# Softmax attention scores: from 96-row bfloat16 stacks to two-part float32r rows in pairs of 64-row tiles, in eight units

### What is the reference?

```python
# second layer, attention: 16 query heads, 4 key heads, head width 16
q = (x @ Wq + bq).reshape(B, N, 16, 16)        # four query heads share one key head
k = (x @ Wk + bk).reshape(B, N, 4, 16)
v = (x @ Wv + bv).reshape(B, N, 4, 16)
scores = einsum('bghnd,bhsd->bghns', q, k)     # 1024 x 1024 for each of 16 heads
attn = softmax(scores / HEAD_DIM ** 0.5, axis=-1)
out = einsum('bghns,bhsd->bghnd', attn, v).reshape(B, N, 256) @ Wo + bo
```

### What was edited?

q and k are split into two float32r parts instead of three bfloat16 parts, and three products of parts (48 rows, 50 with the two rows of the negated maximum) give a score. The stack is held twice, in rows 0 to 49 and 64 to 113; in k's upper copy lie the keys 512 to 1023, in its lower one the keys 0 to 511. Two products, one for each half of the keys, go one behind the other to the two 64-row tiles and to different banks. The attention is walked in eight units (key head by half of the queries). An `s` item is now 128 + 128 keys by 512 queries, as many scores as before; an `mx` item is a pair that takes two of three banks (4, 5, 6); `av` has bank 7 alone. Maxima of units 0 and 1 (64 reductions of 128x512) lie in the feed-forward part, where 76 lay before, and each unit from 0 to 5 holds the 32 of the unit two ahead. `w2` of the feed-forward part moves from banks 6 and 7 to the ring of banks 0 to 3. VectorE's splitting takes one instruction where it took three. The scratch tensors and the query stacks in memory are float32 now, with six loads of 128 KB for each of eight units (it was six for each of four groups).

```diff
-BF16 = mybir.dt.bfloat16
+F32R = mybir.dt.float32r
...
+NU = 2 * KV
+SLOTS = 6
 MX_START = 10
-MX_END = 8
-MX_AHEAD = 12
-KSTACK = 99
+KROWS = 3 * HD
+KSTACK = KROWS + 2
...
-    def maxima(g):
-        return [("mx", g, n, j) for n in range(GR * NT) for j in range(2)]
+    def maxima(u):
+        return [("mx", u, n) for n in range(GR * TT)]
 
     ff = feed_forward_order()
     pieces = [i for i, key in enumerate(ff) if key[0] in ("h0", "h", "w20", "w2p", "w2")]
-    start, end = pieces[MX_START], pieces[-MX_END]
+    start, middle = pieces[MX_START], pieces[len(pieces) // 2 + MX_START // 2]
     o.extend(ff[:start])
-    merge(ff[start:end], maxima(0))
-
-    o.extend(ff[end:end + 2] + [("mt", 0)])
-    second = maxima(1)
-    merge(ff[end + 2:], second[:MX_AHEAD])
+    merge(ff[start:middle], maxima(0))
+    o.extend(ff[middle:middle + 2] + [("mt", 0)])
+    merge(ff[middle + 2:], maxima(1))
+
     main = []
-    for g in range(KV):
-        for c in range(NT):
+    for u in range(NU):
+        for c in range(TT):
             for h in range(GR):
-                main.append(("s", g, c, h))
-                if g and c == 0 and h in (1, 2):
-                    main.append(("ot", g - 1, h - 1))
-                if g and (c, h) == (1, 0):
-                    main.append(("tr", g - 1))
-                if c and h in (2 if c == 1 else 1, 3):
-                    main.append(("av", g, c - 1, h // 2 if c > 1 else h - 2))
-        main.extend([("av", g, NT - 1, 0), ("av", g, NT - 1, 1)])
+                main.append(("s", u, c, h))
+                last = (u, c - 1) if c else (u - 1, TT - 1)
+                if last[0] >= 0 and h in (1, 3):
+                    main.append(("av", *last, h // 2))
+                if u and (c, h) == (0, 3):
+                    main.append(("ot", u - 1))
+                if u and (c, h) == (1, 1):
+                    main.append(("tr", u - 1))
     at = 0
-    for g in range(KV - 1):
-
-        end = main.index(("s", g, NT - 1, 0))
-        merge(main[at:end], maxima(g + 1) if g else second[MX_AHEAD:])
-        o.extend(main[end:end + 2] + [("mt", g + 1)])
-        at = end + 2
-    o.extend(main[at:] + [("ot", KV - 1, 0), ("ot", KV - 1, 1)])
-    o.append(("tr", KV - 1))
+    for u in range(NU - 1):
+
+        end = main.index(("s", u, TT - 1, 2))
+        o.extend(main[at:at + 3] + [("mt", u + 1)])
+        merge(main[at + 3:end], maxima(u + 2) if u + 2 < NU else [])
+        at = end
+    o.extend(main[at:] + [("av", NU - 1, TT - 1, 0), ("av", NU - 1, TT - 1, 1), ("ot", NU - 1), ("tr", NU - 1)])
...
             elif k == "mx":
-                subs = [(key, [4 + key[3]])]
-            elif k == "mt":
-                subs = [(key, [4])]
+                subs = [(key + (r,), [MX_BANKS[(m + r) % 3]]) for r in range(2)]
+                m += 2
+            elif k in ("mt", "tr"):
+                subs = [(key, [MX_BANKS[m % 3]])]
+                m += 1
             elif k == "s":
                 subs = [(key, [0, 1] if key[3] % 2 == 0 else [2, 3])]
             elif k == "av":
-                subs = [(("ot", key[1]), [6, 7])] if key[2:] == (0, 0) else []
-            elif k == "tr":
-                subs = [(key + (j,), [6 + j]) for j in range(2)]
-            elif k == "h0":
-                subs = [(("h",) + key[1:], [n % 4])]
+                subs = [(("ot", key[1]), [7])] if key[2:] == (0, 0) else []
+            elif k in ("h0", "w20"):
+                subs = [(("h" if k == "h0" else "w2",) + key[1:], [n % 4])]
                 n += 1
-            elif k == "w20":
-                subs = [(("w2",) + key[1:], [6 + key[2] % 2])]
...
+        q_own = sb("q_own", [P, 4, GR, HALF], F32R)
+
+        q_buf = [q_own[:, i] for i in range(4)] + [r4_view(f"q_late{i}", [P, GR, HALF], 2048 * i)[:] for i in range(2)]
+        k_stack = sb("k_stack", [P, KV, HALF], F32R)
...
+            def fill_queries(b, u):
+
+                g, j = u // 2, u % 2
+                for r in range(2):
+                    for i, part in enumerate((0, 1, 0)):
+                        row = 64 * r + HD * i
+                        sp.dma_start(q_buf[u % SLOTS][row:row + HD].bitcast(F32),
+                                     q_dram[part, 64 * g:64 * g + 64, j * HALF:(j + 1) * HALF].rearrange("(h d) n -> d h n", d=HD))\
+                            .then_inc(S[f"qs{u % SLOTS}"], 16)
...
                         if k == "pq":
-                            src, bias, parts, left_over = src, bq[:, key[2]:key[2] + 1], [q_parts[:, j, key[2], cut] for j in range(3)], rest[:, i % 2, :]
+                            bias, parts = bq[:, key[2]:key[2] + 1], [q_parts[:, j, key[2], cut] for j in range(2)]
                         else:
-                            src, bias, parts, left_over = src[0:64], bk, [k_parts[:, j, cut] for j in range(3)], rest[0:64, i % 2, :]
+                            src, bias, parts = src[0:64], bk, [k_parts[:, j, cut] for j in range(2)]
                         dve.wait_ge(S["part1"], at(b, "part1", i + 1))
-                        v.scalar_tensor_tensor(left_over, src, bias, parts[0], ALU.add, ALU.subtract).then_inc(S["rest1"], 1)
-                        dve.wait_ge(S["rest1"], at(b, "rest1", i + 1))
-                        v.tensor_copy(parts[1], left_over).then_inc(S["part2"], 1)
-                        dve.wait_ge(S["part2"], at(b, "part2", i + 1))
-                        v.tensor_tensor(parts[2], left_over, parts[1], ALU.subtract).then_inc(S["parts"], 1)
+                        v.scalar_tensor_tensor(parts[1], src, bias, parts[0].bitcast(F32), ALU.add, ALU.subtract).then_inc(S["parts"], 1)
                     elif k == "pv":
                         h = key[1]
                         (src,) = full(dve, b, key)
@@ -995,36 +1010,34 @@
                                         bv_row[:, :].rearrange("p (k d) -> p k d", k=KV).unsqueeze(1).to_broadcast([P, TT, KV, HD]),
                                         ALU.add).then_inc(S["v1"], 1)
                     elif k == "mx":
-                        _, g, n, j = key
-                        (src,) = full(dve, b, key)
-                        if g and (n, j) == (0, 0):
-
-                            dve.wait_ge(S["nm"], at(b, "nm", g))
-                        v.tensor_reduce(neg2[:, n, j:j + 1], src, AX.X, ALU.max, negate=True).then_inc(S["mx"], 1)
-                        if (n, j) == (GR * NT - 1, 1):
-                            dve.wait_ge(S["mx"], at(b, "mx", 2 * (g + 1) * GR * NT))
+                        _, u, n = key
+                        if u and n == 0:
+
+                            dve.wait_ge(S["nm"], at(b, "nm", u))
+                        for r in range(2):
+                            (src,) = full(dve, b, key + (r,))
+                            v.tensor_reduce(neg2[:, n, r:r + 1], src, AX.X, ALU.max, negate=True).then_inc(S["mx"], 1)
+                        if n == GR * TT - 1:
+                            dve.wait_ge(S["mx"], at(b, "mx", 2 * (u + 1) * GR * TT))
                             v.tensor_tensor(neg[:], neg2[:, :, 0], neg2[:, :, 1], ALU.min).then_inc(S["nm"], 1)
                     elif k == "mt":
-                        g = key[1]
+                        u = key[1]
                         (src,) = full(dve, b, key)
-                        m_rest1, m_rest2 = m_rest[:, 0, :], m_rest[:, 1, :]
-                        dve.wait_ge(S["mt1"], at(b, "mt1", g + 1))
-                        v.tensor_tensor(m_rest1, src[0:32, 0:P], m_parts[:, 0, :], ALU.subtract).then_inc(S["mt_r"], 1)
-                        dve.wait_ge(S["mt_r"], at(b, "mt_r", g + 1))
-                        v.tensor_copy(m_parts[:, 1, :], m_rest1).then_inc(S["mt2"], 1)
-                        dve.wait_ge(S["mt2"], at(b, "mt2", g + 1))
-                        v.tensor_tensor(m_parts[:, 2, :], m_rest1, m_parts[:, 1, :], ALU.subtract).then_inc(S["m_parts"], 1)
+                        dve.wait_ge(S["mt1"], at(b, "mt1", u + 1))
+                        v.tensor_tensor(m_parts[:, 1, :], src[0:GR * TT, 0:P], m_parts[:, 0, :].bitcast(F32), ALU.subtract).then_inc(S["m_parts"], 1)
...
                     elif k == "mx":
 
-                        _, g, n, j = key
-                        h, t = n // NT, n % NT
-                        if (n, j) == (0, 0):
-                            if g == 0:
+                        _, u, n = key
+                        h, t = n // TT, n % TT
+                        slot = u % SLOTS
+                        if n == 0:
+                            if u == 0:
                                 pe.wait_ge(S["ks"], at(b, "ks", 96))
-                            pe.wait_ge(S[f"qs{g % 3}"], at(b, f"qs{g % 3}", 96 * (g // 3 + 1)))
-                        take(pe, b, key)
-                        mm(bank[plan[key][0][0]], q_buf[g % 3][0:96, h, t * P:(t + 1) * P],
-                           k_stack[0:96, g, j * HALF:(j + 1) * HALF], start=True, stop=True).then_inc(fills(key), 1)
```

(113 more changed lines are left out.)

95 lines of the change are left out of this document (40 added, 55 removed).

### What did one profiled run look like?

One profiled execution on the slowest core, in us unless ns is written; L12 is line 12 of the kernel. 1 busy time (PEld: TensorE's weight loads), 2 busy tenths in 40 slices (PEclk: granted clock), 3 DMA queues, 4 the chain that ended last, 5 costly groups with the idle time before them and its releaser, 6 DMA issues.

```text
span 7686.0 us, 116641 instructions
## 1 busy us (share of the span) xinstructions
PE 6975.0 (91%) x32960; PEld 3408.3 (44%) x32960; DVE 5291.2 (69%) x11353; ACT 3683.1 (48%) x4935; POOL 1174.7 (15%) x1680
## 2 busy tenths in 40 slices
PE   7798998989999899998999989999899998999988
PEld 5245263452634426354363543535435363452633
DVE  5757678576685757857578575775757767576674
ACT  3353635546354463544545445354454544536345
POOL 1012021120201202012020120201202011020211
PEclk9899999999999999999999999999999999999999
DMA  1101001010100101001010010100101001010010
GB/s 41 31 7 33 6 23 22 7 33 11 27 11 7 33 11 28 11 7 33 11 28 11 7 37 7 28 11 7 37 7 28 11 7 37 7 30 8 7 37 7
DMA packets 109212, 144.49 MB, mean 19 GB/s; under 512 B 25216, under 2 KB 61056, under 8 KB 108544
## 3 DMA queue, kind: packets, MB, share of 16 engines
q1 hardware_dynamic: 108544, 136.32, 8.6%
HBM read 86.43 MB, written 48.23 MB: 18 GB/s over the span
## 4 chain that ended last, share of the span: by engine, by line
PE 46%; issue 26%; DVE 14%; POOL 7%; ACT 5%; DMA 1%; DVEq 1%; SPq 0%; POOLq 0%; ACTq 0%
PE banks L1087 12%; PE bank L1269 11%; DVE neg L1003 8%; PE bank L1241 8%; PE bank L1087 6%; PE banks L1256 5%; POOL r L654 3%; ACT r L773 3%; PE banks L1094 2%; POOL ln_s L638 1%; PE bank L1301 1%; DVE ln_x L866 1%; POOL xs L643 1%; POOL xf L648 1%; POOL ln_s L636 1%
## 5 line engine op out<-in xcount | busy, mean ns | idle before, releaser
L1003 DVE TENSOR_REDUCE neg<-bank 128x1 f32<-128x512 f32 x4096 | 2608.3, 685 | 602.0 <-PE bank L1241 591.2
L773 ACT ACTIVATE r<-banks 128x1024 f32<-128x1024 f32 x2048 | 2017.9, 1026 | 1169.7 <-PE banks L1256 1164.8
L1241 PE MATMUL bank<-k_stack,q_stack 96*128 96x512 bf16 x3072 | 1119.8, 393 | 288.3 <-DVE neg L1003 106.9
L1269 PE MATMUL bank<-r,v_aug 128*32 128x512 f32 x8192 | 1084.4, 604 | 15.4 <-ACT r L773 15.4
L1256 PE MATMUL banks<-q_stack,k_stack 99*128 99x512 bf16 x3072 | 909.4, 386 | 50.5 <-ACT r L773 38.2
L1241 PEld LDWEIGHTS bank<-k_stack,q_stack 96*128 96x128 bf16 x3072 | 271.6, 97 | 1368.2 <-DVE neg L1003 1148.6
L636 POOL TENSOR_TENSOR ln_s<-ln_s,cols 128x1 f32<-128x1 f32 x512 | 130.1, 254 | 4403.8 <-DVE ln_s L872 4403.8
L1087 PE MATMUL bank<-r 128*128 128x130 f32 (+1 forms) x3072 | 570.6, 312 | 13.2 <-DVE r L921 12.3
L1288 PE MATMUL banks<-r_a,w_f 128*128 128x512 f32 x1024 | 530.5, 623 | 29.9 <-DVE r L1050 29.5
L1301 PE MATMUL bank<-w_f,r 128*128 128x256 f32 x2048 | 520.4, 379 | 12.6 <-ACT r L688 12.6
L1087 PE MATMUL banks<-r_b,w_in 128*128 128x512 f32 x1024 | 490.6, 624 | 16.8 <-ACT r_b L700 11.9
(11 more groups left out here) (148 smaller groups left out, 8778.6 us busy)
## 6 DMA issues: line engine op xcount, KB each, us to landing
q_stack<-q_scratch SPq DMA_DIRECT2D x288, 128.0 KB, 6.9
q_scratch<-r SPq DMA_DIRECT2D x16, 1536.0 KB, 8.2
xs<-x SPq DMA_DIRECT2D x64, 256.0 KB, 2.8
out<-xf SPq DMA_DIRECT2D x32, 512.0 KB, 3.0
k_stack<-k_scratch SPq DMA_DIRECT2D x96, 128.0 KB, 5.6
r<-q_scratch SPq DMA_DIRECT2D x96, 128.0 KB, 11.4
k_scratch<-r SPq DMA_DIRECT2D x16, 384.0 KB, 4.2
q_stack<-m_parts SPq DMA_DIRECT2D x144, 8.0 KB, 1.9
```

The source lines that it names most:

```text
L773: a(probs[:, 4 * (c % 2) + h, :], ps03[:, lo:lo + 2, :].rearrange("p a n -> p (a n)"), ACT.Exp, scale=1.0 / HD ** 0.5).then_inc(S["p"], 1)
L1003: v.tensor_reduce(neg2[:, n, j:j + 1], src, AX.X, ALU.max, negate=True).then_inc(S["mx"], 1)
L1241: mm(bank[plan[key][0][0]], q_buf[g % 3][0:96, h, t * P:(t + 1) * P], k_stack[0:96, g, j * HALF:(j + 1) * HALF], start=True, stop=True).th ...
L1269: last = mm(bank[6 + j][32 * h:32 * h + 32, :], v_aug[:, c, g, :], probs[:, 4 * (c % 2) + h, j * HALF:(j + 1) * HALF], start=(c == 0), sto ...
```

### How fast was the old version?

| what | value |
|---|---|
| median of 3 runs | 7684.63 us (7682.11 to 7687.14) |
| span of the profiled execution | 7686.0 us |
| TensorE (PE) busy | 6975.0 us, 91% |
| VectorE (DVE) busy | 5291.2 us, 69% |
| ScalarE (ACT) busy | 3683.1 us, 48% |
| mean granted TensorE clock | 0.979 of full speed |

### What was predicted before the run?

VectorE was taken to bound units with maxima, ScalarE the last two; savings of 9, 2 and 5 us less 2 lost gave 14 us a turn, over 16 turns 224 us: 7460 us, range 7290 to 7670.

### Faster or slower?

The kernel needs nearly the same time, 0.27% more.

The changed kernel took 7707.2 us (median of 16 runs, 7689.06 to 7721.66), the kernel before 7686.55 us (16 runs, 7681.83 to 7691.38). The ratio is 1.0027, with a 95% interval of 1.002 to 1.0033: slower by a quarter of a per cent, where 7460 us and a gain of 3% had been forecast. The changed kernel also spreads more, 33 us from the fastest to the slowest run against 10 us.

The account below looks back on a forecast made before the run.

Parts of the forecast that it names:

- That a float32r product costs one pass and the pair overlaps: TensorE in the second attention: a pair in two row tiles costs about 0.3 us, a unit 18 us instead of 22.5.
- The way it named to the other side: Float32r needs four passes, or two without tile overlap: unit with maxima 36 us instead of 25, kernel near 9000 us; slower 0.15.
- That the attention saves 11 us a turn: Second attention: six units with maxima save 1.5 us each, 9 us; the last two, bound by ScalarE's exponentials, save 2.
- The price of a unit: VectorE in an attention unit: 32 reductions at about 0.65 us are 21 us, 22 with small operations, 23.5 with gaps; before about 25.
- That the feed-forward part saves 5 us by 12 reductions fewer: Feed-forward part: 12 reductions fewer free some 8 us of VectorE, but TensorE is nearly as full, so 5 us counted.
- That larger loads and handoffs cost 2 us: Query scratch grows from 1.5 to 2 MB on an exposed 8.2 us transfer, and smaller units add handoffs: 2 us lost.

### Why was the prediction wrong?

The forecast was 7460 us, 14 us a turn less than before. Point by point:

- **That a float32r product costs one pass and the pair overlaps: right.** Four products show 0.63 us where four serial bfloat16 ones showed 1.03. The way it named to the other side, float32r at several passes and 9000 us, did not come.
- **That the attention saves 11 us a turn: the step that failed.** It took 194.2 us in the mean (192.6 in the median turn), where the kernel before took 192.1. Two things were wrong in it.
  - The price of a unit (one of the eight parts of the attention; six of them hold 32 reductions for the maxima). It was put at 23.5 us, from 32 reductions of 0.65 us and small gaps. At a granted clock of 1.00 it is 25.0 us: reductions in a row cost 0.66 us each, and VectorE stands idle for 2.05 us at the unit's end. With the transposition of the maxima put later, 1.82 us of idle time stayed at that place and 1.25 us came up behind it (7777.5 us in all), so moving the handoff does not remove it. The 25 us of the kernel before, which were set against it, were for 30 reductions in the mean; for 32 that kernel took 27.2 us. The change moved 12 reductions into the attention, 192 in place of 180, and the forecast has them in its sum only as a gain of the feed-forward part.
  - The clock, of which the next point tells.
- **That TensorE's clock stays: never put as a term, and false.** The attention ran at a clock of 0.98 to 0.99 before; after the change it is at 0.95 in the best turns (188.7 us), 0.91 in the usual ones and down to 0.82. Even in a best turn every second unit ends at a clock of 0.50, VectorE is idle there for 3.28 us in place of 2.05, and the unit takes 26.1 us. The first unit takes 30.6 us (clock 0.78), in a usual turn 34.8 (0.61). With every score product issued twice, the clock is 1.00 there in every turn but the first, the first unit takes 26.6 us, the attention 190.4, and the kernel 7642.4 us, faster with more work. At full clock the changed kernel's attention would take about 182 us (an estimate: 26.6 us for the first unit as in that run, five units of 25.0 and the 30.9 us behind them), 10 less than before the change. So the clock costs about 12 us a turn of the measured mean, some 190 us in all.
- **That the feed-forward part saves 5 us by 12 reductions fewer: failed.** It took 74.8 us after 74.3. With twelve reductions put back there it took 80.0 us and the attention 182.0, 7632.6 us in all. So the 12 fewer did save 5.2 us, and the rest of the change took them back. The page of the profile has a candidate. TensorE's wait ahead of the first of the two products of this part for VectorE's last step of the sine rose from 29.5 to 72.9 us, and all idle time ahead of the second product from 12.6 to 29.7 us, about 3.8 us a turn. The second product moved into the banks of the first with the change; whether that is the reason was not tested by a run.
- **That larger loads and handoffs cost 2 us: too small.** The first maxima product comes 22.4 us after the store, before 18.7. The store lands in 10.4 us (8.2), the query loads in 9.0 (6.9); TensorE waits 9.03 us for them in one turn, before 6.98.
- **Not seen: 4.6 us a turn won outside.** From the last score product to the next store it takes 184.9 us, before 189.5. The traces show 0.9 us of it between the last score product and the first output product (the last `av`, copy and transposition, which is one chain where it was two), and about 1.3 us in the splitting of the last q and k, where one VectorE instruction stands for three. The rest was not located.

Together, in median turns: 3.7 + 0.5 + 0.5 - 4.6 = 0, where -14 was forecast. The measured 20 us lie in the turns with a lower clock: the first and the last attention alone take 208.8 and 201.6 us, before 192.6 and 192.1.

**The main cause of the outcome:** the change takes work from TensorE and would save about 10 us a turn in the attention, but there TensorE's granted clock falls with it, from 0.99 to between 0.82 and 0.95, and this costs about 12 us a turn; what the change wins and loses elsewhere (3.7 and 0.5 lost, 4.6 won) nearly cancels. That the clock falls for want of work is shown by the run with the score products issued twice: at a clock of 1.00 in the attention it took 7642.4 us, against 7707.2, and the two figures of 10 and 12 us are estimates from rows at full clock. What it is in the added products that keeps the clock up, no run tells: TensorE's busy share alone is not it, since a kernel in which both products of a pair went to one tile stayed at 0.50 with TensorE busy for 24 of 24 us. Beside it stands VectorE. While maxima are taken its reductions set the pace, so even at full clock TensorE's saved time turns in part into waits. With maxima over half of the scores the changed kernel fell by 370 us to 7337.1 and the kernel before by 311 to 7377.1: 40 us apart, with a turn's attention 12 us shorter where the clock was 0.99 and 4 us shorter where it was 0.92.

The Trainium skill, page "TensorE: Matmul & The Clock Gate", section "What's actually happening", says that the gate's default state is the throttled one and that activity releases it. By that rule a relieved TensorE can end at the lower level, and the run with scores issued twice agrees (1.00 in place of 0.86 to 0.95). The kernel with both products of a pair in one tile does not agree if activity is read as TensorE's busy share: its rows show 24.00 of 24 us busy at a clock of 0.50, and the measurement decides.

The Trainium skill, page "VectorE: DVE Perf Modes", section "The perf-mode tier table (the rule you actually need)", lists the reduction as an operation that only has the slowest mode. No run here shows the mode itself; what the traces show is 685 ns on 512 columns in both kernels and 419 ns on 256 in the changed one.

### What carries over to other kernels?

Read the granted clock stage by stage after each change, before the busy shares: a busy share that falls on TensorE can bring a lower clock with it, and a time that differs from turn to turn (188.7 to 208.8 us for the same work) is the sign. To learn what the clock costs, issue some products twice: here the kernel became faster by 65 us. Ask also which engine stands right behind TensorE, and halve that engine's work in a trial, in both kernels. And moving reductions between stages is a change of its own, to be priced at both ends: twelve of them put back gave 5.2 us more in one stage and 10.6 less in the other, of which part is the clock.

### What was not expected of the hardware?

- Added products made the kernel faster: 65 us less with 16 more pairs in each of eight units, through the clock (0.977 against 0.940).
- TensorE's clock stood at 0.50 for whole windows in which it was busy without a gap, when each score product used 50 or 48 rows of one tile and the products came one behind the other (904 to 952 us of that run, whose pairs of products both go to the lower rows). The 96-row and 99-row products of the kernel before kept 0.99 at 177.5 of 192 us busy. Which of the differences does it (rows in use, type, order) no run here tells.
- At the lower clock four heads' `av` products take 1.8 times as long, and VectorE waits for the maxima products behind them. The timeline of the kernel after, at 1247 us:

```profile
1247.39 1.93 PE L1286 MATMUL bank<-r,v_aug 128*32 128x512 f32 x8
1247.49 1.29 DVE L1019 TENSOR_REDUCE neg<-bank 128x1 f32<-128x512 f32 x2 [0.28 <-PE bank L1257]
1249.25 0.29 PEld L1257 LDWEIGHTS bank<-k_stack,q_own 48*128 48x128 f32 x2 [1.66 <-DVE neg L1019]
...
1250.08 1.29 DVE L1019 TENSOR_REDUCE neg<-bank 128x1 f32<-128x512 f32 x2 [1.30 <-PE bank L1257]
```

`av` shows 1.93 us where it shows 1.06 at full clock, and VectorE waits 1.30 us for its next pair.
